# A decoder layer's prologue: inverse roots of two pairs in one chain, values projected apart from queries and keys, a second parts buffer, loads in another order

**Profiler page.** One profiled execution on the slowest core, in us unless ns is written; L12 is line 12 of the kernel. 1 busy time (PEld: TensorE's weight loads), 2 busy tenths in 40 slices (PEclk: granted clock), 3 DMA queues, 4 the chain that ended last, 5 costly groups with the idle time before them and its releaser, 6 DMA issues. The chain is left out here.

```text
span 1005.9 us, 19345 instructions
## 1 busy us (share of the span) xinstructions
PE 871.3 (87%) x7708; PEld 402.5 (40%) x7708; DVE 540.3 (54%) x1151; ACT 739.6 (74%) x1109; POOL 232.6 (23%) x122
## 2 busy tenths in 40 slices
PE   5758999999999999998999987999998576579883
PEld 2422233323332233222333325766665344365652
DVE  7952354435444444441243336888898465635676
ACT  2337999889999899998999975788888454533425
POOL 4423012211221022137100005445554100010000
PEclk9778999999999999998999997999999789789997
DMA  3277133112211221135400003111500030000004
GB/s 123 60 118 161 46 85 85 45 31 75 75 48 28 74 75 51 31 111 136 133 7 7 12 14 108 43 43 49 189 1 2 25 143 3 2 3 2 3 2 167
DMA packets 92312, 60.70 MB, mean 60 GB/s; under 512 B 41009, under 2 KB 87985, under 8 KB 91825
## 3 DMA queue, kind: packets, MB, share of 16 engines
q1 hardware_dynamic: 92208, 59.28, 21.2%
HBM read 42.48 MB, written 16.78 MB: 59 GB/s over the span
## 5 line engine op out<-in xcount | busy, mean ns | idle before, releaser
L601 ACT ACTIVATE prob<-S 128x1024 f32<-128x1024 f32 x512 | 480.4, 1028 | 51.0 <-PE S L394 50.9
L408 PE MATMUL O<-prob,vall 128*32 128x512 f32 x2048 | 249.0, 604 | 0.0
L394 PE MATMUL S<-qst,kst 64*128 64x512 f16 x1024 | 169.3, 387 | 18.2 <-ACT prob L601 10.4
L394 PEld LDWEIGHTS S<-qst,kst 64*128 64x128 f16 x1024 | 35.3, 94 | 193.9 <-ACT prob L601 171.6
L408 PEld LDWEIGHTS O<-prob,vall 128*32 128x32 f32 x2048 | 53.9, 110 | 118.1 <-issue 110.8
L921 POOL TENSOR_TENSOR early<-early 128x1024 f32<-128x1024 f32 x11 | 21.9, 1986 | 281.4 <-DVE early L714 281.4
L327 PE MATMUL X<-wqkv,early 128*128 128x256 f32 (+1 forms) x176 | 67.3, 516 | 10.4 <-DVE parts L683 10.4
L1417 POOL TENSOR_TENSOR pn<-pr,rden 128x1024 f32<-128x1024 f32 x32 | 60.7, 1902 | 38.5 <-DVE rden L1341 38.5
L714 DVE COPY early<-X 128x512 f32<-128x512 f32 x22 | 15.2, 691 | 78.5 <-PE X L327 78.5
L1410 POOL TENSOR_TENSOR x_all<-early 128x1024 f32<-128x1024 f32 x8 | 18.9, 2364 | 162.4 <-POOLq L76 118.7
L728 DVE COPY oT<-O 128x512 f32<-128x512 f32 x32 | 22.0, 688 | 57.1 <-PE O L408 57.1
(11 more groups left out here) (187 smaller groups left out, 1363.2 us busy)
## 6 DMA issues: line engine op xcount, KB each, us to landing
qk_parts<-parts SPq DMA_DIRECT2D x64, 128.0 KB, 2.0
qst<-qk_parts SPq DMA_DIRECT2D x96, 64.0 KB, 2.4
kst<-qk_parts SPq DMA_DIRECT2D x96, 64.0 KB, 2.4
attn_scratch<-attn SPq DMA_DIRECT2D x32, 128.0 KB, 2.1
w<-in_W SPq DMA_DIRECT2D x1, 4096.0 KB, 12.5
w<-in_W2T SPq DMA_DIRECT2D x1, 4096.0 KB, 12.8
out<-x_all SPq DMA_DIRECT2D x8, 512.0 KB, 2.9
at<-attn_scratch SPq DMA_DIRECT2D x24, 128.0 KB, 2.6
```

The costliest lines, as they stand in the source:

```text
L394: mm = pe.matmul(S[tile % 3][:, parity * QW:(parity + 1) * QW], kst[rows, b % 2, pair, kt * P:(kt + 1) * P], qst[rows, b % 2, pair, qh * Q ...
L408: mm = pe.matmul(O[h * VW:(h + 1) * VW, :], vall[:, (b * KT + kt) % VSLOTS, g * HG + h, :], prob[:, n % PROBS, h, :], start=(kt == 0), sto ...
L601: nc.scalar.activation(prob[:, n % PROBS, 2 * j:2 * j + 2, :].rearrange("p h q -> p (h q)"), S[tile % 3][:], ACT.Exp, scale=1.0 / (D ** 0. ...
```

**Old kernel.**

- median of three runs: 1006.97 us (1001.66 to 1007.29)
- profiled execution: time, span: 1007.65 us, 1005.9 us
- busy in the span: TensorE, ScalarE: 871.3 us (87%), 739.6 us (74%)
- busy in the span: VectorE, GpSimd: 540.3 us (54%), 232.6 us (23%)
- mean granted TensorE clock: 0.947 of full speed

**Reference program.**

```python
qkv = einsum('bnc,cd->bnd', x, w_qkv).reshape(B, N, 3, 16, 16)
q, k = rmsnorm(q, q_scale), rmsnorm(k, k_scale)   # x * rsqrt(mean(x*x) + eps) * scale, by head
q, k = apply_rope(q, k)                           # x * cos + rot(x) * sin
attn = softmax(einsum('bqhd,bkhd->bhqk', q * 0.25, k))
out = einsum('bhqk,bkhd->bqhd', attn, v) @ w_proj + b_proj
```

**Modification.**

- TensorE projects queries and keys of pairs 0 to 3 first (`project_both`), and values apart from them (`project_v`), between the transposes. ScalarE's order follows.
- VectorE finds the inverse roots of pairs 0 and 1 in one chain, and those of pairs 2 and 3 in one (`inverse_roots_of_two`, twice as wide). Pair 4 keeps its own chain.
- Pairs 1 and 3 have parts in a buffer of their own, in a piece of `qst` that is still unused (`odd_parts`).
- The loads of the first batch's stacks: `FIRST_HEADS` is now half of all heads (the first two groups) and not a quarter. The later heads of both halves are loaded after all of these, and are waited for at group 2 and not at group 1.
- Pairs 1 to 4 wait for their own load of x (`x_next`).

```diff
+        odd_parts = qst[:, 1, 0:2, :].rearrange("p s (c u t) -> p s c u t", c=4, u=2)
+        wide = qst[:, 1, 2:3, :].rearrange("p j t -> p (j t)").bitcast(F32)
+        ms2, rstd2, nt2, nh2 = (wide[:, a:a + 128].rearrange("p (n w) -> p n w", n=2) for a in range(0, 512, 128))
...
-        FIRST_HEADS, LATER_HEADS, ALL_HEADS = slice(0, HG // 2), slice(HG // 2, H // 2), slice(0, H // 2)
+        FIRST_HEADS, LATER_HEADS, ALL_HEADS = slice(0, H // 4), slice(H // 4, H // 2), slice(0, H // 2)
...
+        def parts_of(p):
+
+            return odd_parts if p in (1, 3) else parts
...
-            for p in range(4):
-                store_parts(p)
-                if p % 2 == 1:
-                    sp.wait_ge(parts_written, PART_STORES * (p + 1))
-                    col = (p - 1) * 2 * P
-                    load_stacks(sp, (1, 0), 0, col, 4 * P, FIRST_HEADS, early_stacks[p // 2])
-                    load_stacks(sp, (1, 0), 0, col, 4 * P, LATER_HEADS, stacks_loaded[0])
+            store_parts(0)
+            store_parts(1)
+            sp.wait_ge(parts_written, PART_STORES * 2)
+            load_stacks(sp, (1, 0), 0, 0, 4 * P, FIRST_HEADS, early_stacks[0])
+            store_parts(2)
+            store_parts(3)
+            sp.wait_ge(parts_written, PART_STORES * 4)
+            load_stacks(sp, (1, 0), 0, 4 * P, 4 * P, FIRST_HEADS, early_stacks[1])
+            for half in range(2):
+                load_stacks(sp, (1, 0), 0, half * 4 * P, 4 * P, LATER_HEADS, stacks_loaded[0])
+            sp.wait_ge(v_ps, 2 * AHEAD)
             load_x(8, 5, x_late[0])
...
             pe.wait_ge(w_loaded, 16)
-            project(0)
-            pe.wait_ge(ident_loaded, 16)
-            for p in range(4):
-                project(p + 1)
-                pe.wait_ge(qn_ready, p + 1)
-                for u in range(2):
-                    wait(pe, parts_ready, 2 * (p - 1) + u + 1)
-                    turn_parts(p, u, (X, O)[u])
+            for p in range(4):
+                project_both(p)
+            project_v(0)
+            pe.wait_ge(ident_loaded, 16)
+            turn_both(0)
+            project_v(1)
+            turn_both(1)
+            project_both(4)
+            project_v(2)
+            turn_both(2)
+            project_v(3)
+            turn_both(3)
+            project_v(4)
...
-                        elif i % GPB == 0 or i == 1:
+                        elif i % GPB == 0 or i == GPB // 2:
                             pe.wait_ge(stacks_loaded[i // GPB % 2], stacks_of(i // GPB))
...
@@ scalar: high_part
-                    if u == 0:
-                        wait(act, parts_written, PART_STORES * p)
+                    if u == 0 and p >= 2:
+                        act.wait_ge(parts_written, PART_STORES * 2)
...
@@ scalar: order
-            evacuate(0)
-            squares(0)
-            for p in range(4):
-                evacuate(p + 1)
-                squares(p + 1)
-                high_part(p)
+            for p in range(2):
+                raw_out(p)
+                squares(p)
+            raw_out(2)
+            squares(2)
+            raw_out(3)
+            v_out(0)
+            high_part(0)
+            v_out(1)
+            high_part(1)
+            squares(3)
+            raw_out(4)
+            squares(4)
+            v_out(2)
+            high_part(2)
+            v_out(3)
+            high_part(3)
+            v_out(4)
...
@@ vector: order
-            for p in range(4):
-                product(p)
-                mean_square(p)
-                if p > 0:
-                    for u in range(2):
-                        low_part(p - 1, u, (X, O)[u])
-                inverse_root()
-                normalised(p)
+            for p in range(2):
+                product(p)
+                mean_square(p)
+            inverse_roots_of_two()
+            normalised(0)
+            normalised(1)
+            product(2)
+            low_parts(0)
+            mean_square(2)
+            low_parts(1)
+            product(3)
+            mean_square(3)
+            inverse_roots_of_two()
+            normalised(2)
+            normalised(3)
             product(4)
             mean_square(4)
-            for u in range(2):
-                low_part(3, u, (X, O)[u])
+            low_parts(2)
+            low_parts(3)
             inverse_root()
             normalised(4)
```

More of the change, by code:

```diff
@@ L154, in attention_phases @@
         w_loaded, tables_loaded, ident_loaded = sem("w_loaded"), sem("tables_loaded"), sem("ident_loaded")
-        x_first, x_rest, x_late = sem("x_first"), sem("x_rest"), [sem(f"x_late{n}") for n in range(4)]
+        x_first, x_next, x_rest = sem("x_first"), sem("x_next"), sem("x_rest")
+        x_late = [sem(f"x_late{n}") for n in range(4)]
         table_step, tables_ready, flag_ready = sem("table_step"), sem("tables_ready"), sem("flag_ready")
@@ L226, in store_parts @@
                             .rearrange("(c p) t -> p c t", p=P)
-                        src = parts[:, part, 2 * a:2 * a + 2].rearrange("p c u t -> p c (u t)")
+                        src = parts_of(p)[:, part, 2 * a:2 * a + 2].rearrange("p c u t -> p c (u t)")
                         sp.dma_start(dst, src).then_inc(parts_written, 16)
@@ L279, in _ @@
             sp.dma_start(sin[:], io["sin"]).then_inc(tables_loaded, 16)
-            load_x(1, 4, x_rest)
+            load_x(1, 4, x_next)
             sp.dma_start(ident[:], io["ident"]).then_inc(ident_loaded, 16)
             load_x(5, 3, x_rest)
-            for p in range(4):
-                store_parts(p)
-                if p % 2 == 1:
-                    sp.wait_ge(parts_written, PART_STORES * (p + 1))
-                    col = (p - 1) * 2 * P
-                    load_stacks(sp, (1, 0), 0, col, 4 * P, FIRST_HEADS, early_stacks[p // 2])
-                    load_stacks(sp, (1, 0), 0, col, 4 * P, LATER_HEADS, stacks_loaded[0])
+            store_parts(0)
[9 more added lines that the diff above has]
+            sp.wait_ge(v_ps, 2 * AHEAD)
             load_x(8, 5, x_late[0])
@@ L331, in wait_x @@
                     pe.wait_ge(x_first, 16)
+                elif p < AHEAD:
+                    pe.wait_ge(x_next, 16)
                 elif p < 8:
-                    pe.wait_ge(x_rest, 32)
+                    pe.wait_ge(x_rest, 16)
                 else:
@@ L340, in turn_parts, with project_both @@
                 mm.then_inc(t_ps, 1)
-            def project(p):
+            def project_both(p):
                 wait_x(p)
@@ L348, in project, with project_v @@
                     mm.then_inc(qk_ps, 1)
+            def project_v(p):
+                for u in range(2):
                     wait(pe, v_ready, 2 * (p - 1) + u + 1)
@@ L352, in project, with turn_both @@
                     mm.then_inc(v_ps, 1)
-            pe.wait_ge(w_loaded, 16)
-            project(0)
-            pe.wait_ge(ident_loaded, 16)
-            for p in range(4):
-                project(p + 1)
+            def turn_both(p):
                 pe.wait_ge(qn_ready, p + 1)
@@ L362, in _ @@
                     turn_parts(p, u, (X, O)[u])
+            pe.wait_ge(w_loaded, 16)
+            for p in range(4):
[11 more added lines that the diff above has]
+            project_v(4)
             pe.wait_ge(flag_ready, 1)
@@ L563, in _, with raw_out @@
         def _(act):
-            def evacuate(p):
+            def raw_out(p):
                 for u in range(2):
@@ L570, in evacuate, with v_out @@
                     nc.scalar.copy(raw[:, p % 2, u, :], S[u][:, 0:512]).then_inc(raw_ready, 1)
+            def v_out(p):
+                for u in range(2):
                     act.wait_ge(v_ps, 2 * p + u + 1)
@@ L582, in high_part @@
                     act.wait_ge(t_ps, 2 * p + u + 1)
-                    if u == 0:
-                        wait(act, parts_written, PART_STORES * p)
-                    nc.scalar.copy(parts[:, 0, :, u, :], (X, O)[u][:].rearrange("p (c t) -> p c t", c=4)) \
+                    if u == 0 and p >= 2:
+                        act.wait_ge(parts_written, PART_STORES * 2)
+                    nc.scalar.copy(parts_of(p)[:, 0, :, u, :], (X, O)[u][:].rearrange("p (c t) -> p c t", c=4)) \
                         .then_inc(hi_ready, 1)
             act.wait_ge(pads_set, 1)
-            evacuate(0)
-            squares(0)
-            for p in range(4):
-                evacuate(p + 1)
-                squares(p + 1)
-                high_part(p)
+            for p in range(2):
[16 more added lines that the diff above has]
+            v_out(4)
             for n in range(GROUPS * 2 * KT):
@@ L664, in mean_square @@
                 dve.wait_ge(sq_ready, p + 1)
-                ins = nc.vector.tensor_reduce(ms[:], sq[:].rearrange("p u (h d) -> p (u h) d", d=D), AX.X, ALU.add)
+                ins = nc.vector.tensor_reduce(ms2[:, p % 2] if p < 4 else ms[:],
+                                              sq[:].rearrange("p u (h d) -> p (u h) d", d=D), AX.X, ALU.add)
```

(29 more changed lines are left out.)

**Forecast.** The prediction took the exponential stage on ScalarE as the bound, its start set by the prologue's last low part. Terms 8.3 + 3.5 - 1 gave about 11 us less, so 996 us, range 989 to 1004.

**After the run.** About level: a run takes 0.46% less time than it did.

The changed kernel takes 999.4 us (median of 20 runs, 993.3 to 1005.8), the kernel before 1004.62 us (20 runs, 998.4 to 1010.19). The ratio is 0.9954, with a 95% interval of 0.9937 to 0.9971: 4.6 us less, clear of the noise but under 1%. The profiled execution of after has a span of 1000.7 us at a mean granted clock of 0.954.

A forecast was written before the change was run, and what follows sets the result against it.

The forecast's parts named there:

- What bounds the kernel: Prologue before ScalarE's 512 exponentials: moving pair 3's last low part earlier moves the scores, the whole exponential stage and the end.
- The wait for the parts buffer: ScalarE in the prologue: own buffer for odd pairs removes its 8.30 us wait for the single parts buffer.
- The chains of roots: VectorE in the prologue: two of four chains go, 3 us each; of 6 us only 3 to 4 kept.
- strongest rival: Prologue: GpSimd sharing stretches wide chains, later work runs unoverlapped; eats the 11 us and 3 more, 1010 us; no separate chance.
- The last loads: Stack loads before the scores of keys 512 and up: twice the bytes must arrive first, 1 us back.

**Why the prediction was right, and which step of it failed.**

The forecast was 996 us in a range of 989 to 1004, about 11 us faster; the measured median is 999.4 us, 4.6 us faster. The direction and the range held; the size was more than double, and of the three outcomes the likeliest by the forecast (faster by over 1%, 0.53) did not come, but the second (within 1%, 0.42). That 996 lies only 3.4 us off is in part luck: it was counted down from a median of three runs, 1006.97 us, which is 2.35 us above the median of 20.

**The main cause of the gain.** Before, ScalarE waited 8.30 us to write pair 3's high part until the store of pair 2 had freed the buffer `parts`. In the changed kernel that wait is gone, and with it the whole stage of exponentials starts earlier. In the order of before either of two parts of the change removes it: the new load order alone, which takes 16 of 32 loads out from in front of that store, ran at 0.9920 of the time before (0.9890 to 0.9950), own buffers for pairs 1 and 3 alone at 0.9959 (0.9932 to 0.9986), both together at 0.9925. In the changed kernel itself the second buffer is needed: without it ScalarE waits 6.38 us at the same place and the time is 1.0030 of before (1.0004 to 1.0057).

**What bounds the kernel, right.** The forecast said that the start of the scores of keys 512 and up carries the whole stage of exponentials with it. In the traces of before and after these scores moved from 81.05 to 77.57 us, the 17th exponential from 92.37 to 88.29, and the 229th, near 310 us, still is 4.0 us earlier. Nothing was given back later in that stage, and the later heads, now loaded last, held nothing up.

**The wait for the parts buffer, right in size, half right in cause.** The forecast took 8.3 us off for this wait and 1 us back for the longer last loads, 7.3 in all. The kernel before with own buffers and load order, and nothing else, started the scores 8.9 us earlier, so these two terms were 1.6 us too small together. The forecast named only the buffer as remedy and the loads ahead of the store only in passing.

**The chains of roots, wrong. This is the step that failed.** The forecast had two chains fewer save 6 us, 3 to 4 of them kept, and put the rest of the rearrangement at nothing. Before, the four chains lasted 8.0, 3.2, 7.1 and 3.2 us, 21.5 in all. After, the two lasted 11.3 and 8.0 us, 19.3 in all, and each gives its first result only at its end: pair 0 was scaled at 32.17 us and not at 24.78 (about 1.8 of the 7.4 us are weights that arrived later in this execution), pair 3 at 55.47 and not at 54.07 (no more than the weights). With the chains single again in the otherwise whole change, the scores began 3.4 us earlier, 1.7 of them again the weights. So pairing cost 1.7 us where it was to save 3.5. Taken together, paired chains, split projections and the new orders cost 3.5 us: with own buffers and load order alone the scores began at 72.17 us, in the whole change at 77.57, of which 1.9 are weights.

**Where the 3.5 us arise.** "At equal weights" takes off the time by which the first weights arrived later in one profiled execution than in the other. That the scores move by as much is assumed; the scaling of pair 0 did, by 1.82 us for weights 1.87 us later. At equal weights pair 3 is scaled 0.7 us later than with own buffers and load order alone. Another 1.2 come between that and the last low part, where TensorE's transposes of pair 3 wait 1.41 us for the low parts of pair 2; 1.3 because pair 3's stores are issued only at 63.58, behind the 3.2 us of issue of pair 2's, so that the loads began 4.8 us after the last low part and not 3.45; and 0.3 in the loads. Most of the cost is thus that the results of two pairs come close together and then queue. How much of it the split of the projections has is not shown: with single chains the split, with ScalarE's new order, made the scores 1.8 us later at equal weights (74.21 against 72.17 us, 0.2 of them weights), but there ScalarE's order, made for paired chains, brought its first high part late and VectorE waited 3.25 us for it, a wait that the changed kernel does not have.

**Why the chain is long, underestimated.** The forecast knew the mechanism from one operation of 2.39 us beside a GpSimd addition of 2.34 us, and its strongest rival, 1010 us, had the wide chains stretched by several such operations with both pairs waiting. That stretching came true, but cost 3.3 us by what taking it away gave back, not 14. The sum did not count that in the new order GpSimd's work on pair 0, pair 1 and the start of pair 2 lies in one chain, so that the chain's first six operations took 1.20 to 2.40 us each and not 0.29. When GpSimd was held back until the chain had ended, the same chain took 5.02 us and not 11.28, the scores began 3.3 us earlier, and the kernel ran at 0.9915 of the time before (the changed kernel: 0.9954). The Trainium skill says the same in "SBUF — State Buffer", sections "Who interferes with whom" and "Summary: rules for kernel authors": a VectorE operation with two SBUF inputs contends with a GpSimd operation that reads SBUF, the second to issue blocks until the first has finished, and `tensor_reduce` on trn2 never contends. The traces agree, with 2.40 us against 0.29 for the former, and 1.21 us beside GpSimd for the latter, as without it.

**The last loads, within the scatter.** The forecast gave 1 us back, because 16 loads now carry twice the bytes ahead of the scores. From first load to scores it took 10.4 us after and 9.9 before. The other kernels with the new load order took 9.9 to 10.5 us, and the one with own buffers and the old order 10.2, so an effect of the bytes is not shown.

The sum at the scores as profiled: the last low part 5.3 us earlier, less 1.3, less 0.5, is 3.5 us, or 5.2 at equal weights against a forecast of 11; the 17th exponential is 4.1 us earlier, and the kernel 4.6 us (2.9 to 6.3 by the interval) faster.

What stays open: the kernels with ratios from 0.9915 to 0.9959 are told apart by one timeline each, and their intervals overlap in part. The profiled executions also differ in the stages behind attention, where the program is the same: from ScalarE's first copy of cross-attention to the end of the span 390.6 us in one of them (986.9 less 596.3), 396.3 in another (1007.6 less 611.3). The kernel without the split (0.9925) and that with split and single chains (0.9935) are not apart in device time. The changed kernel was not run with the old load order, nor with paired chains and unsplit projections.

**What to carry to other kernels.**

Before giving a wait a second buffer, look at what stands in the queue ahead of the transfer that ends it: here moving 16 loads behind one store was worth at least as much as the whole change, without a byte of memory. A merged chain gives its first result only at its end: count when the first result is out, what runs beside it, and what the results queue for when they come out together, not the sum of busy time. Here the merged chain took 11.28 us beside GpSimd's work and 5.02 without; pairing cost 1.7 us at the scores as it was, and with GpSimd held the scores began 1.7 us earlier than with single chains in the same surroundings, all at equal weights. An order made for one engine's new rhythm has to be judged with it: ScalarE's new order brought a wait of 3.25 us as soon as VectorE's chains were single again. When a change has several parts, run each alone: here own buffers alone and load order alone each gave about the whole gain or more, and the rest gave part of it back.

**What the hardware showed that was not expected.**

- A chain of small dependent VectorE operations beside a stream of GpSimd operations goes forward by about one operation for each of GpSimd's: 0.29 us became 1.2 to 2.4 us. GpSimd loses too: an addition that takes 2.35 us elsewhere took 3.22 to 3.23 us where a VectorE product ran beside it.
- One more wait made a kernel faster: with GpSimd held, 0.9915 against 0.9954 without, and scores 3.3 us earlier in timelines whose weights came within 0.15 us of each other.
- After a wait of 6.00 us for data TensorE was granted 0.50 of its clock (1.2 GHz) from 77 to 81 us; a kernel that waited 1.34 us had 1.00 (2.4 GHz) in the same window. From the scores to the 17th exponential took 10.72 us in the one and 8.97 in the other, so a shorter wait in front of a matmul stage was worth 1.75 us beyond the earlier start of the scores.
- The first weights, 768 KB, were there at 5.91 to 6.13 us in six executions and at 7.80 and 7.95 us in two, with the same transfers ahead of them.
